# Table loads ahead of waits, a norm's spread straight from its column, and sampling distances in two pieces

## What was changed

Three things. `table` issues an activation of one column of constants, so that the load of its function's table stands where it is called: at the start of a norm (Sqrt), before the wait for the scaled norm (Gelu), and at the start of the projections and two attentions (Exp). The diagonal goes: TensorE takes the column of reciprocals, repeated over 128 columns, as its stationary operand and the identity as the moving one, one matmul per tile of 128 tokens. In the loop the x distances come in two pieces of 1152 columns, both on VectorE; the softmax's division for tiles 2 to 7 is made once, on the exponentials (864 columns), and only for tiles 0 and 1 on the sums; the strip masks move from the fifth to the seventh unit of a half-tile, the splits of later weights from four to two per half-tile.

```diff
+    def table(self, act, func, of):
+        act.activation(self.sb(f"table_{func.name}", [P, 1])[:, :], of, func)
...
     def spreads(self, pe, n):
-        pe.wait_ge(self.diag_ready, n + 1)
-        pe.matmul(self.spread[n], const(self.cst, "ones"), self.diag[:, n, :], start=True, stop=True).then_inc(self.spread_ready, 1)
+        pe.wait_ge(self.rstd_ready, n + 1)
+        for i in range(self.tiles):
+            last = pe.matmul(self.spread[n][:, i * TILE:(i + 1) * TILE], self.rstd[:, n, i:i + 1].broadcast_to([P, P]), const(self.cst, "ident"), start=True, stop=True)
+        last.then_inc(self.spread_ready, 1)
...
-    def diagonal(self, dve, n):
+    def inverse(self, dve, n):
         dve.wait_ge(self.std_ready, n + 1)
         dve.reciprocal(self.rstd[:, n, :], self.std[:, n, :]).then_inc(self.rstd_ready, 1)
-        shape = [P, self.tiles, TILE]
-        dve.wait_ge(self.rstd_ready, n + 1)
-        dve.tensor_tensor(self.diag[:, n, :].rearrange("p (i t) -> p i t", t=TILE), const(self.cst, "ident").unsqueeze(1).broadcast_to(shape),
-                          self.rstd[:, n, :].unsqueeze(2).broadcast_to(shape), ALU.mult).then_inc(self.diag_ready, 1)
...
     def on_act(self, act, *gains_wait):
+        if not gains_wait:
+            self.ph.table(act, ACT.Sqrt, const(self.cst, "ident", 0, 1))
...
                 norm.on_act(act)
+                ph.table(act, ACT.Gelu, const(cst, "ident", 0, 1))
...
+        def shares():
+            dve.wait_ge(self.rtotal_ready, count)
+            dve.tensor_tensor(by_group, by_group, rtotal.unsqueeze(3).broadcast_to(list(by_group.shape)), ALU.mult).then_inc(self.share_ready, 1)
...
-PIECES = 3
+PIECES = 2
...
                 def flip_core(t, s):
-                    pe.wait_ge(normed, 2 * (t + 1))
+                    if t in Located.TILES[0]:
+                        pe.wait_ge(normed, 2 * (t + 1))
+                    else:
+                        pe.wait_ge(group_ready, 2 * (t + 1) * HG)
...
+                ph.table(act, ACT.Gelu, column(vecs, "L0_dw_b"))
                 for n in range(2):
                     norm2.finish(act, n)
...
-                distance_x(0)
...
                 def masked(i):
                     pool.wait_ge(hd_ready, i + 1)
-                    pool.wait_ge(located.exp_ready, part(i))
+                    if part(i) == 1:
+                        pool.wait_ge(located.exp_ready, 1)
+                    else:
+                        pool.wait_ge(located.share_ready, 1)
...
-                        if u == PIECES:
+                        if u == 3:
                             distance_y(i + 1)
-                        elif u == PIECES + 1:
-                            distance_x(i + 1)
...
-                others = dict(zip((1, 3, 5, 7, 8, 10, 12, HU + 10, HU + 12), located.dve_steps(dve, 1)))
-                others.update((n, lambda m=m: low_weights(m)) for m, n in zip(range(split.count), (n for n in range(5 * HU, units) if n % HU in (1, 3, 5, 8))))
+                others = dict(zip((1, 3, 5, 7, 8, 10, 12, HU + 10, HU + 12, HU + 14), located.dve_steps(dve, 1)))
+                others.update((n, lambda m=m: low_weights(m)) for m, n in zip(range(split.count), (n for n in range(5 * HU, units) if n % HU in (1, 4))))
...
-                for piece in range(PIECES - 1):
+                for piece in range(PIECES):
                     distance_x(0, piece)
...
-                    elif u == 1 and i:
+                    elif u == 1 and i and part(i - 1) == 1:
                         normalize_points(i - 1)
                     if i + 1 < 2 * NT:
                         if u in (0, 2):
                             distance_x(i + 1, u // 2)
-                        elif u == 4:
+                        elif u == 6:
                             which_strip(i + 1)
...
-                normalize_points(2 * NT - 1)
...
+                ph.table(act, ACT.Exp, column(vecs, "L1_bq"))
...
+                ph.table(act, ACT.Exp, const(cst, "ident", 0, 1))
```

More of the change, by code:

```diff
@@ L105 @@
     NROW += _k
-CST = [("ident", P), ("mean", 1), ("centre", P), ("ones", P), ("grid_x", GP), ("grid_y", NT * GP), ("iota_x", W), ("iota_r", STRIP),
+CST = [("ident", P), ("mean", 1), ("centre", P), ("grid_x", GP), ("grid_y", NT * GP), ("iota_x", W), ("iota_r", STRIP),
        ("iota_s", NS), ("pair", 2), ("half1", NH2), ("half2", NH2), ("vhead1", NH2 * C // 2), ("vhead2", C // 2),
@@ L130, in constants @@
     put("centre", np.eye(P) - 1.0 / C)
-    put("ones", np.ones(P))
     gx = (p % W)[:, None, None] + np.repeat(lin, K0)[None, None, :] + np.zeros((1, G, 1))
@@ L214, in __init__ @@
     def __init__(self, ph, banks, count, source, result, gain, shift, cst, func=ACT.Identity, size=CH, tag="", scratch=None):
+        self.ph = ph
         self.count, self.size, self.source, self.result, self.gain, self.shift, self.cst, self.func = count, size, source, result, gain, shift, cst, func
@@ L219, in __init__ @@
         self.var = [banks[:, count + n, 0:self.tiles] for n in range(count)]
-        self.squares, self.diag = scratch or LayerNorm.scratch(ph, count, size)
+        self.squares = scratch or LayerNorm.scratch(ph, count, size)
         self.std = ph.sb(tag + "std", [P, count, self.tiles])
         self.rstd = ph.sb(tag + "rstd", [P, count, self.tiles])
-        names = ("centred", "squared", "var_ready", "std_ready", "rstd_ready", "diag_ready", "spread_ready", "gained", "scaled", "done")
-        (self.centred, self.squared, self.var_ready, self.std_ready, self.rstd_ready, self.diag_ready, self.spread_ready,
+        names = ("centred", "squared", "var_ready", "std_ready", "rstd_ready", "spread_ready", "gained", "scaled", "done")
+        (self.centred, self.squared, self.var_ready, self.std_ready, self.rstd_ready, self.spread_ready,
          self.gained, self.scaled, self.done) = (ph.sem(tag + s) for s in names)
@@ L228, in scratch @@
     def scratch(ph, count, size=CH):
-        return ph.sb("squares", [P, count, size]), ph.sb("diag", [P, count, size])
+        return ph.sb("squares", [P, count, size])
     def centre(self, pe, n):
@@ L299, in on_dve @@
         for n in range(self.count):
-            self.diagonal(dve, n)
+            self.inverse(dve, n)
         for n in range(self.count):
@@ L431, in __init__ @@
         self.top, self.total, self.rtotal = (ph.sb(s, [P, NT, G]) for s in ("top", "total", "rtotal"))
-        names = ("k_scaled", "k_bounded", "k_raised", "k_rounded", "row_ready", "top_ready", "less_top", "exp_ready", "total_ready", "rtotal_ready")
+        names = ("k_scaled", "k_bounded", "k_raised", "k_rounded", "row_ready", "top_ready", "less_top", "exp_ready", "total_ready", "rtotal_ready", "share_ready")
         (self.k_scaled, self.k_bounded, self.k_raised, self.k_rounded, self.row_ready, self.top_ready, self.less_top, self.exp_ready,
-         self.total_ready, self.rtotal_ready) = (ph.sem(s) for s in names)
+         self.total_ready, self.rtotal_ready, self.share_ready) = (ph.sem(s) for s in names)
     def views(self, part):
@@ L478, in inverse @@
             dve.reciprocal(rtotal, total).then_inc(self.rtotal_ready, 1)
-        return [scaled, bounded, raised, rounded, row_in_strip, largest, less, sums, inverse]
+        def shares():
+            dve.wait_ge(self.rtotal_ready, count)
+            dve.tensor_tensor(by_group, by_group, rtotal.unsqueeze(3).broadcast_to(list(by_group.shape)), ALU.mult).then_inc(self.share_ready, 1)
+        return [scaled, bounded, raised, rounded, row_in_strip, largest, less, sums, inverse] + [shares] * part
     def exponentials(self, act, part):
@@ L568, in conv_layer @@
         spare = [val[u][:, 0:BP, SC:SC + W] for u in range(2)]
-        names = ("dx_ready", "dx_last_ready", "abs_ready", "hx_ready", "dy_ready", "dabs_ready", "hd_ready", "hy_ready", "pick_ready",
+        names = ("dx_ready", "abs_ready", "hx_ready", "dy_ready", "dabs_ready", "hd_ready", "hy_ready", "pick_ready",
                  "wgt_ready", "flipped", "evacuated", "val_ready", "picked_ready", "group_ready", "normed",
                  "core_flipped", "core_evacuated", "mixed_ready", "added")
-        (dx_ready, dx_last_ready, abs_ready, hx_ready, dy_ready, dabs_ready, hd_ready, hy_ready, pick_ready,
+        (dx_ready, abs_ready, hx_ready, dy_ready, dabs_ready, hd_ready, hy_ready, pick_ready,
          wgt_ready, flipped, evacuated, val_ready, picked_ready, group_ready, normed,
@@ L717, in size_x @@
                     d = hx[:, i % 2, piece * PP:(piece + 1) * PP]
[L718 to L721, removed]
+                    act.wait_ge(dx_ready, i * PIECES + piece + 1)
                     act.activation(d, d, ACT.Abs).then_inc(abs_ready, 1)
@@ L762, in _ @@
                             hat_y(i + 1)
-                        elif u > 2:
+                        elif 2 < u < 3 + 2 * PIECES:
                             (size_x if u % 2 else hat_x)(i + 1, (u - 3) // 2)
@@ L795, in weights @@
                         pool.wait_ge(hy_ready, i + 1)
```

(11 more changed lines are left out.)

## The program it belongs to

```python
def ln(x, g, b):
    m = x.mean(-1, keepdims=True)
    v = ((x - m) ** 2).mean(-1, keepdims=True)
    return (x - m) * rsqrt(v + EPS) * g + b

# layer 0, channels last, G = 16 groups of 8 channels, P = 9 points
xn = ln(x, ln1_g, ln1_b)
xproj = xn @ inp_w + inp_b
x1 = gelu(ln(depthwise3x3(xn) + dw_b, dwln_g, dwln_b))
offset = x1 @ off_w + off_b
m = softmax((x1 @ mask_w + mask_b).reshape(B, H, W, G, P), axis=-1)
core = sample(xproj, offset, m)       # bilinear, weighted by m, summed over P
x = x + core @ out_w + out_b
x = x + gelu(ln(x, ln2_g, ln2_b) @ mlp_w1 + mlp_b1) @ mlp_w2 + mlp_b2
# layer 1: global attention (softmax over 1024 tokens)
# layer 2: norm, attention in 8 x 8 windows + 9 x 9 depthwise convolution, norm + MLP (gelu)
# layer 3: norm, attention over patch embeddings, norm + MLP (gelu)
```

## Where the time went without the edit

| what | value |
|---|---|
| time before, median of 3 (lowest to highest) | 699.77 us (698.5 to 699.95) |
| profiled execution: its time; span of its slowest core, core 4 | 701.91 us; 700.4 us |
| spans of the 8 cores, and their mean granted clocks | 693.0 to 700.4 us, 0.878 to 0.918 |
| TensorE / VectorE / ScalarE / GpSimd busy | 85% / 73% / 53% / 55% |
| L870, VectorE, x distances, 128x768, x32 | 48.3 us, 1512 ns each |
| L785, GpSimd, x distances, 128x768, x16 | 25.7 us, 1604 ns each |
| L910, VectorE, normalisation of a half-tile, x16 | 17.0 us, 1064 ns each |
| L800, GpSimd, weights of a unit, x144 | 302.3 us, 2120 ns each |

### Its profile

How to read it: one execution, slowest core, us unless ns; L and a number is a source line. 1 busy time by engine, 2 the same in 40 slices (tenths; PEclk the granted TensorE clock), 3 DMA queues, 4 the chain that set the end, 5 groups by cost and what they waited for, 6 DMA issues and landing times. The chain is left out here.

```text
span 700.4 us, 15293 instructions; the slowest of 8 cores (693.0 to 700.4 us)
## 1 busy us (share of the span) xinstructions
PE 596.7 (85%) x5514; PEld 517.5 (74%) x5514; DVE 509.1 (73%) x692; ACT 370.2 (53%) x522; POOL 388.3 (55%) x242
## 2 busy tenths in 40 slices
PE   6868989999998999999999996867887677788576
PEld 4538979999887999999999994635754455366365
DVE  3975999999999999999999975555735553262525
ACT  4275565568555666666666742536636333343234
POOL 2149989899987999999999970011011121001210
PEclk8779999999999999999999997788987567577677
DMA  8000000000000000000000002800000000710000
GB/s 253 30 1 1 2 2 1 1 2 1 2 1 2 2 2 1 3 1 2 1 2 1 2 2 70 290 1 1 1 15 1 2 4 3 229 71 2 2 1 15
DMA packets 2520, 18.00 MB, mean 26 GB/s; under 512 B 784, under 2 KB 1168, under 8 KB 1936
## 3 DMA queue, kind: packets, MB, share of 16 engines
q1 hardware_dynamic: 2448, 17.03, 7.5%
HBM read 16.77 MB, written 0.26 MB: 24 GB/s over the span
## 5 line engine op out<-in xcount | busy, mean ns | idle before, releaser
L666 PE MATMUL l_banks<-l_vs,l_wgt_t 128*128 128x88 f32 x2304 | 349.9, 260 | 9.7 <-DVE l_picked L898 9.1
L666 PEld LDWEIGHTS l_banks<-l_vs,l_wgt_t 128*128 128x128 f32 x2304 | 345.0, 192 | 14.4 <-issue 13.8
L648 PE MATMUL l_banks<-cst,l_wgt 128*128 128x128 f32 x1152 | 312.7, 273 | 2.7 <-POOL l_wgt L800 2.7
L800 POOL TENSOR_TENSOR l_wgt<-l_hx,l_hy 128x1024 f32<-128x1024 f32 x144 | 302.3, 2120 | 22.0 <-PE l_banks L648 18.3
L740 ACT ACTIVATE l_wgt_t<-l_banks 128x1024 f32<-128x1024 f32 x144 | 147.6, 1025 | 125.5 <-PE l_banks L666 121.7
L648 PEld LDWEIGHTS l_banks<-cst,l_wgt 128*128 128x128 f32 x1152 | 203.2, 177 | 3.9 <-issue 3.9
L898 DVE TENSOR_TENSOR l_picked<-l_banks,l_pick 128x704 f32<-128x704 f32 x144 | 126.8, 881 | 26.5 <-PE l_banks L666 26.5
L904 DVE TENSOR_REDUCE l_core<-l_picked 128x8 f32<-128x792 f32 x128 | 123.2, 963 | 0.0
L722 ACT ACTIVATE l_hx<-l_hx 128x768 f32<-128x768 f32 x48 | 40.3, 840 | 16.5 <-DVE l_hx L870 16.5
L870 DVE TENSOR_TENSOR l_hx<-l_om,cst 128x768 f32<-128x768 f32 x32 | 48.3, 1512 | 0.0
L727 ACT ACTIVATE l_hx<-l_hx 128x768 f32<-128x768 f32 x48 | 40.2, 837 | 0.3
(11 more groups left out here) (325 smaller groups left out, 842.1 us busy)
## 6 DMA issues: line engine op xcount, KB each, us to landing
bands<-in_bands SPq DMA_DIRECT2D x1, 6144.0 KB, 23.5
conv<-in_conv SPq DMA_DIRECT2D x1, 4096.0 KB, 18.6
late<-in_late SPq DMA_DIRECT2D x1, 2496.0 KB, 15.1
conv<-in_conv SPq DMA_DIRECT2D x1, 1024.0 KB, 6.2
cst<-in_cst SPq DMA_DIRECT2D x1, 876.5 KB, 10.1
x<-in_x SPq DMA_DIRECT2D x2, 256.0 KB, 3.6
early<-in_early SPq DMA_DIRECT2D x1, 344.0 KB, 5.3
rows<-in_rows SPq DMA_DIRECT2D x1, 344.0 KB, 7.5
```

The costliest lines, as they stand in the source:

```text
L648: last = pe.transpose(flip[n % 2][:, p, :], wgt[:, n % 3, p].rearrange("t r x -> t (r x)"), const(cst, "ident"))
L666: last = pe.matmul(val[n % 2][:, p, 0:SC], wgt_t[:, n % 2, p, :], vs[:, g].rearrange("p c k -> p (c k)"), start=True, stop=True)
L800: pool.tensor_tensor(wgt[:, n % 3], hx[:, i % 2, u * UP:(u + 1) * UP, :].unsqueeze(2).broadcast_to([P, UP, STRIP, W]), hy[:, i % 2, u * UP ...
```

## On the chip

The edit saved 3.9% of the run time.

The changed kernel takes 672.41 us (median; 670.9 to 674.31) against 699.86 us beside it: a ratio of 0.9613, 95% interval 0.9582 to 0.9645, so 27.5 us less where 14.3 were forecast. In the profiled executions the slowest core's span went from 700.4 to 672.0 us.

What follows compares the result with a forecast made beforehand. TensorE was taken to pace the sampling loop, VectorE early on, and a serial chain with table loads the short stages behind. 11.5 + 0.5 + 3, less a little, gave about 14 us: 699.8 to 685.5 us, range 680 to 692.

Steps and rivals of the forecast that it cites:

- the sampling loop: Sampling loop: early losses of some 4 us against later gains of 2 to 4 us, net about zero, within 4 us.
- The pieces grow in proportion: Sampling loop: VectorE's two distance pieces grow from 1.51 to about 2.27 us, 1.5 us more in each of 16 half-tiles.
- The masks' move only spreads the load: Sampling loop: no separate gain for the masks; VectorE's loads lying further apart win back 2 to 4 us later.
- The first four or five half-tiles lose 4 us: Sampling loop: early half-tiles, paced by VectorE, lose some 4 us; later ones win back 2 to 4 us of stalls.
- GpSimd loses 1.6 us per half-tile: Sampling loop: GpSimd has 1.6 us less work per half-tile, but the loop is not waiting for it.
- Table loads: Stages behind the loop: nine loads of 1.28 us leave the path, 11.5 us; the window attention's may give half a microsecond.
- The spread: Seven norms: diagonal and its handover leave the chain, about 3 us gained in all.
- The price of 0.66 us: Norms: the diagonal and its handover took 0.66 us, from 683.63 to 684.29, ahead of the spread.
- The 0.1 to 0.3 us allowed for more matmuls: Norms: the new spread's twice or four times as many matmuls cost 0.1 to 0.3 us more.
- The way to slower: Sampling loop: longer distance pieces hold back every half-tile's picks, 24 us against 14 gained, about 710 us; slower has 0.05.

## Looking back

### Why the prediction was wrong

The direction was right, the size was not: 14.3 us forecast, 27.5 measured, 672.4 us against 685.5 (range 680 to 692). The step that failed is the sampling loop, forecast to net zero within 4 us; it became 13.6 us shorter.

**Main cause.** In the sampling loop VectorE's operations that read two tensors from SBUF wait for the GpSimd operation under way, and the new order took most of these waits out. Before, the strip masks took 2.00 us in the mean and 1.01 at the shortest, the division of 64 columns 1.06 against 0.23 us, a distance piece of 768 columns 1.51 against 0.95 us. The pick, which reads one of its two tensors from PSUM, took 0.82 to 0.89 us in all 144 cases. After, the masks take 1.08 us, 12 of 16 divisions are gone, and TensorE, which had 49.6 of 50 us busy at best and 46.8 to 47.3 between 100 and 250 us, has 50.0 from 250 to 400 us.

Two single changes show it. With the masks put back into the fifth unit, and the second weight split moved out of their way, the masks took 2.00 us again, the loop 358.4 instead of 353.8 us (mean of the eight cores), and the kernel 0.970 of before instead of 0.961. With the division put back on the sums, at 1.07 us each, the loop took 357.1 us. This loss lies in the three half-tiles where a weight split follows the division in the same unit and waits too (2.42 us): they took 70.7 us on every core instead of 66.8. In the kernel's whole time it is not clear of noise (0.9652 against 0.9613). With the whole order put back the loop took 367.5 us, and the kernel 0.986 of before.

The Trainium skill states the rule behind this (SBUF — State Buffer, Who interferes with whom): "A DVE instruction with two SBUF inputs contends with a GpSimd instruction that reads SBUF", and the order of issue decides which of the two blocks. The trace agrees: masks begun 0.6 us into a GpSimd operation of 1.92 us took 2.16 us, those begun at its end 0.97 us.

Point by point:

- *The pieces grow in proportion, 1.51 to 2.27 us, 24 us more on VectorE.* Wrong. They grew to 1.57 us, 1.7 us more in all. The 1.51 us held about half a microsecond of waiting, which is no matter of columns: at their shortest, 768 columns took 0.95 and 1152 columns 1.35 us. Work was scaled that was partly wait.
- *The masks' move only spreads the load.* Wrong; the operation itself halved, 14.8 us less on VectorE.
- *The first four or five half-tiles lose 4 us, the later ones win back 2 to 4.* Wrong in the first part, too small in the second. The first two lost nothing (49.1 and 49.2 us); the third to fifth gained 2.7 us, the sixth to eighth 6.8 us, the rest 4.1 us. The 2 to 4 us were to come from loads that lie further apart on VectorE; the wider spacing of the weight splits, taken alone, had no part: crowded again, the kernel took 672.77 us.
- *GpSimd loses 1.6 us per half-tile, but the loop does not wait for it.* Of TensorE's waits this holds (2.7 us in all for GpSimd's weights), but VectorE's operations waited for GpSimd inside their own durations. Whether giving up its piece would have helped the old order alone was not tried. The new order needs it: with a 768-column operation put back on GpSimd the loop took 371.5 us and GpSimd was busy 49.47 of 50 us.
- *Table loads, 11.5 us for nine and 0.5 for a tenth.* Nearly right in size: with the loads back behind their waits the kernel was 0.9766 of before instead of 0.9613, 10.7 us (8 to 13). By loads alone it is partly luck: in the norm ahead of the window attention the early load saved 2.45 us and not 1.28, and with it TensorE's granted clock stayed at 1.00 where it had fallen to 0.50.
- *The spread, about 3 us.* Not seen: tables and spread together gave 9.8 us (8.4 to 11.2), no more than the tables alone. The price of 0.66 us was read from the last norm, where the halves have 256 tokens and the diagonal was on the chain. There the gain is real: with the new spread and without the early loads the first scaling came 1.88 us after the root instead of 2.41. But in the first norm behind the loop, with halves of 512, the diagonal stood beside TensorE's variance of the second half, and the first scaling came 5.56 us after the first variance instead of 5.57, both at half clock. The 0.1 to 0.3 us allowed for more matmuls did not appear either: four or sixteen of them took 3.76 us. The chain that ended last of the changed kernel, in the last norm (start, length, what):

```profile
656.96 0.17 ACT l3m_std L262
...
657.15 1.28 ACT L202
...
658.64 0.51 ACT l3m_x_high L386
```

 The early Gelu load (L202) just fills the wait for the scaled norm: the scaling ends at 658.54 us, and ScalarE goes on 0.10 us later, as it did without the early load.
- *The way to slower: the longer pieces hold back the picks in every half-tile, 24 us.* It did not come, as the pieces hardly grew. Late picks exist, but where two waiting operations meet in one unit: with the masks put into the unit of a weight split the loop took 369.2 us, 10.1 more than with the two kept apart.

Left open: the two restorations cost the loop 4.6 and 3.3 us singly, 7.9 of the 14.0 (means of the eight cores). That they add was not tried, nor the two-piece distances alone on the old order, so some 6 us have no run of their own. Why GpSimd stands in the middle of an operation in the fifth unit and at an end in the seventh was read from the timelines, not varied. Behind the loop part of the gain may be clock: before, two cores had a granted clock of 0.81 between 600 and 660 us and needed 268 us from the last pick to the end, the six others 0.66 to 0.68 and 272 to 274 us; the changed kernel had 0.76 to 0.86.

### What to carry to other kernels

Before scaling an operation of VectorE by its columns, look for the shortest duration of the same form in the trace: the gap between shortest and mean was waiting for GpSimd here, and for the masks it moved with the place of the operation (2.00 to 1.08 us) at the same size. Place operations on two SBUF inputs where GpSimd is just through, and keep two of them from standing together ahead of a result that TensorE needs: a division alone cost the loop nothing, with a weight split behind it 1.3 us per half-tile. A price read from one chain holds only where the same neighbour is idle: the diagonal cost half a microsecond in the last norm and nothing where TensorE was still busy with the other half.

### What the hardware showed that was not expected

A stall of under 3 us in the loop cost more than itself. With masks and split in one unit, TensorE waited 2.74 us for the pick and then ran at half its clock for some 6 us (busy time by window of that run; the clock is the third figure from the end):

```profile
186.00:188.00 2.00, 2.00 (x23) 2.00 (x22) 2.00 (x2) 1.19 (x2) 2.00 (x2) 1.00 0.00 0
188.00:190.00 2.00, 0.92 (x10) 0.71 (x8) 2.00 (x2) 1.02 (x1) 2.00 (x1) 1.00 0.00 0
190.00:192.00 2.00, 0.34 (x2) 0.37 (x3) 2.00 (x3) 0.00 (x0) 2.00 (x2) 0.71 0.00 0
192.00:194.00 2.00, 2.00 (x12) 2.00 (x12) 2.00 (x3) 0.00 (x0) 0.48 (x1) 0.50 0.00 0
194.00:196.00 2.00, 2.00 (x13) 2.00 (x12) 0.08 (x1) 0.00 (x0) 0.00 (x0) 0.50 0.00 0
196.00:198.00 2.00, 2.00 (x15) 2.00 (x14) 1.45 (x2) 1.03 (x1) 1.84 (x1) 0.58 0.00 0
198.00:200.00 2.00, 2.00 (x23) 2.00 (x22) 0.70 (x2) 0.45 (x1) 1.32 (x3) 1.00 0.00 0
```

TensorE is idle from about 189 to 191.7 us, the granted clock is 0.50 (1.2 GHz) from 192 to 196 us, and 12 or 13 matmuls run in 2 us instead of 23. A shorter wait can do it, and need not: in the third half-tile of the changed kernel TensorE waited 1.73 us on core 0 and 1.64 us on core 2. The first core then had a clock of 0.50, the second stayed at 1.00:

```profile
118.00:120.00 2.00, 2.00 (x13) 2.00 (x12) 2.00 (x3) 1.36 (x2) 0.88 (x1) 0.50 0.00 0
```

```profile
118.00:120.00 2.00, 2.00 (x23) 2.00 (x22) 2.00 (x4) 1.60 (x2) 1.14 (x2) 1.00 0.00 0
```

This is the difference between 25.4 and 23.7 us in that half-tile. With the division put back on the sums, a wait of 1.73 us was followed by 0.50 on one core and by 1.00 on another. A late pick of VectorE can therefore be dearer than the wait that the profile lists for it.
